# Routing with the third and fourth turn ahead, 64-column logits, and part of the marks on ScalarE

### What does this kernel compute?

```python
def _L0_ffn_ref(x, Wg, w1, w2):               # x is the layer norm of the tokens
    xr = x.reshape(-1, d)                     # 4096 tokens of 128
    C = (S + E - 1) // E                      # 16 experts, 256 places each
    gate = softmax(xr @ Wg, axis=-1)
    idx = argmax(gate, axis=1)
    gates_s = take_along_axis(gate, idx[:, None], axis=1)[:, 0]
    onehot = one_hot(idx, E)
    loc = sum((cumsum(onehot, axis=0) - 1) * onehot, axis=1)
    valid = loc < C
    dispatched[idx, minimum(loc, C)] = xr     # then cut to the first C places
    h = relu(einsum('ecm,emf->ecf', dispatched, w1))
    expert_out = einsum('ecf,efm->ecm', h, w2)
    combined = expert_out[idx, minimum(loc, C - 1)] * (gates_s * valid)[:, None]

x = x + 0.5 * ffn(layernorm(x))
x = x + attn(layernorm(x))
x = x + 0.5 * ffn(layernorm(x))
```

### Which lines change?

Three edits. The centred gate weights are kept in four equal copies side by side, and a logits matmul of the first routing streams all four: it writes 64 columns, of which the next tile's matmul overwrites the last 48 (the last tile's spill over into columns that the count starts anew). PE's order is changed: turn 2 goes ahead of count 0, turn 3 ahead of count 1, and logits 3 ahead of table 0. And of the eight marks per group three (in the last group two) go to ACT, behind its fourth copy and weight load: ACT computes the square of the distance between place number and place, and then one Relu of 1 minus that over all its tiles, which is 1 where the two are equal and 0 elsewhere. DVE marks the other five (six). The table waits for both.

```diff
+COPIES = 4
+SCALAR_MARKS = (3, 3, 3, 2)
...
-        wg_centred = sb("wg_centred", [P, EXPERTS], F32)
+        wg_centred = sb("wg_centred", [P, COPIES, EXPERTS], F32)
...
-            nc.vector.tensor_tensor(wg_centred[:, :], wg_sb[:, :], psum[:, 7, 0:EXPERTS], ALU.subtract
+            nc.vector.tensor_tensor(wg_centred[:, :, :], wg_sb[:, :].unsqueeze(1).broadcast_to([P, COPIES, EXPERTS]),
+                                    psum[:, 7, 0:EXPERTS].unsqueeze(1).broadcast_to([P, COPIES, EXPERTS]), ALU.subtract
                                     ).then_inc(wg_ready, 1)
...
-                i = nc.tensor.matmul(psum[:, 4 + g % 2, t * EXPERTS:(t + 1) * EXPERTS],
-                                     x_t[g % 2][:, t * P:(t + 1) * P], wg_centred[:, :], start=True, stop=True)
+                i = nc.tensor.matmul(psum[:, 4 + g % 2, t * EXPERTS:(t + COPIES) * EXPERTS],
+                                     x_t[g % 2][:, t * P:(t + 1) * P],
+                                     wg_centred[:, :, :].rearrange("p n e -> p (n e)"), start=True, stop=True)
...
-            for t in range(GROUP):
+            for t in range(GROUP - SCALAR_MARKS[g]):
                 i = nc.vector.tensor_scalar(marks[g % 2][:, t, :], place_iota[:, :],
                                             all_loc[:, g * GROUP + t:g * GROUP + t + 1], None, ALU.is_equal)
             i.then_inc(places_marked, 1)
+
+        def mark_last_places(act, g):
+
+            first = GROUP - SCALAR_MARKS[g]
+            act.wait_ge(all_loc_ready, g + 1)
+            if g >= 2:
+                act.wait_ge(table_placed, g - 1)
+            for t in range(first, GROUP):
+                i = nc.scalar.activation(marks[g % 2][:, t, :], place_iota[:, :], ACT.Square, scale=-1.0,
+                                         bias=all_loc[:, g * GROUP + t:g * GROUP + t + 1])
+            i.then_inc(distances_squared, 1)
+            act.wait_ge(distances_squared, g + 1)
+            nc.scalar.activation(marks[g % 2][:, first:, :], marks[g % 2][:, first:, :], ACT.Relu, scale=-1.0,
+                                 bias=v_ring[:, 0, 0, 0, HEAD_DIM:HEAD_DIM + 1]).then_inc(last_places_marked, 1)
...
             pe.wait_ge(places_marked, g + 1)
+            pe.wait_ge(last_places_marked, g + 1)
             pe.wait_ge(rhs_ready, g + 1)
...
                 load_w2(act, g)
+            act.wait_ge(ring_cleared, 2)
+            act.wait_ge(iotas_ready, 2)
+            for g in range(GROUPS):
+                mark_last_places(act, g)
             act_experts(act, 0)
...
             group_logits(pe, 1)
+            turn_group(pe, 2)
             count_group(pe, 0)
-            turn_group(pe, 2)
+            turn_group(pe, 3)
             count_group(pe, 1)
             group_logits(pe, 2)
-            turn_group(pe, 3)
+            group_logits(pe, 3)
             add_to_table(pe, 0)
-            group_logits(pe, 3)
             count_group(pe, 2)
```

More of the change, by code:

```diff
@@ L208, in macaron_block_kernel @@
         places_marked = sem("places_marked")
+        distances_squared = sem("distances_squared")
+        last_places_marked = sem("last_places_marked")
         table_placed = sem("table_placed")
@@ L641, in gate_logits @@
                 i = nc.tensor.matmul(psum[:, bank, t * EXPERTS:(t + 1) * EXPERTS], xn_t[:, s % 2, t * P:(t + 1) * P],
-                                     wg_centred[:, :], start=True, stop=True)
+                                     wg_centred[:, 0, :], start=True, stop=True)
             i.then_inc(logits_ready, 1)
```

### What did one profiled run look like?

How to read it: one execution, slowest core, us unless ns; L and a number is a source line. 1 busy time by engine, 2 the same in 40 slices (tenths; PEclk the granted TensorE clock), 3 DMA queues, 4 the chain that set the end, 5 groups by cost and what they waited for, 6 DMA issues and landing times.

```text
span 647.3 us, 13279 instructions
## 1 busy us (share of the span) xinstructions
PE 578.0 (89%) x4973; PEld 308.8 (48%) x4973; DVE 442.5 (68%) x949; ACT 366.0 (57%) x503; POOL 396.1 (61%) x630
## 2 busy tenths in 40 slices
PE   4869749989889999999999999989989799899991
PEld 4858649967322323333333323323323233689991
DVE  5645524246979888988988988978988690246651
ACT  2104313201258888888887887877877689135550
POOL 1147758254886677789888888855732514227773
PEclk9579988989779999999999999999999899999997
DMA  9504695314222142152152162151141100124430
GB/s 273 193 25 107 188 203 147 109 32 160 91 79 83 44 155 85 59 165 92 52 176 81 44 198 71 33 175 54 40 159 50 42 19 6 33 69 145 137 95 22
DMA packets 62098, 64.60 MB, mean 100 GB/s; under 512 B 8438, under 2 KB 46095, under 8 KB 62034
## 3 DMA queue, kind: packets, MB, share of 16 engines
q1 hardware_dynamic: 49897, 47.82, 24.2%
q10 hardware_dynamic: 8041, 7.75, 4.7%
q0 software_dynamic: 4096, 8.18, 4.5%
HBM read 37.04 MB, written 23.66 MB: 94 GB/s over the span
## 4 chain that ended last, share of the span: by engine, by line
PE 65%; POOL 5%; issue 4%; ACT 4%; DVE 3%; SPq 2%; DMA 1%; POOLq 0%; DVEq 0%
PE psum L1472 19%; PE psum L1449 11%; PE psum L1381 9%; PE psum L828 6%; PE psum L808 6%; PE psum L344 4%; ACT probs L1458 3%; PE psum L1245 3%; DVE neg_max L1393 2%; POOL prep_xn L1203 2%; PE psum L641 1%; PE psum L1261 1%; PE psum L1487 1%; PE psum L800 1%; ACT out_t L1481 1%
## 5 line engine op out<-in xcount | busy, mean ns | idle before, releaser
L1393 DVE TENSOR_REDUCE neg_max<-psum 128x2 f32<-128x1024 f32 x256 | 305.2, 1220 | 53.0 <-PE psum L1381 39.0
L1458 ACT ACTIVATE probs<-psum 128x1024 f32<-128x1024 f32 x256 | 260.9, 1025 | 73.2 <-PE psum L1449 63.9
L1472 PE MATMUL psum<-probs,v_ring 128*32 128x256 f32 x2048 | 166.9, 399 | 2.0 <-ACT probs L1458 1.3
L1381 PE MATMUL psum<-k_ring,q_ring 48*128 48x512 bf16 x512 | 100.8, 392 | 9.5 <-ACT probs L1458 7.2
L1449 PE MATMUL psum<-q_ring,k_ring 51*128 51x512 bf16 x512 | 101.5, 393 | 5.4 <-DVE neg_max L1393 3.8
L1449 PEld LDWEIGHTS psum<-q_ring,k_ring 51*128 51x128 bf16 x512 | 24.6, 93 | 114.5 <-issue 68.0
L1472 PEld LDWEIGHTS psum<-probs,v_ring 128*32 128x32 f32 x2048 | 40.8, 109 | 67.7 <-issue 53.0
L828 PE MATMUL psum<-w_sb,hidden 128*128 128x128 f32 x512 | 67.4, 277 | 0.0
L828 PEld LDWEIGHTS psum<-w_sb,hidden 128*128 128x128 f32 x512 | 65.1, 194 | 1.6
L808 PE MATMUL psum<-slot_xn_t,w_ring 128*128 128x256 f32 x256 | 62.5, 388 | 0.9 <-ACT slot_xn_t L836 0.9
L840 ACT ACTIVATE hidden<-psum 128x512 f32<-128x512 f32 x64 | 38.2, 597 | 44.0 <-PE psum L808 23.2
(11 more groups left out here) (182 smaller groups left out, 619.9 us busy)
## 6 DMA issues: line engine op xcount, KB each, us to landing
w_ring<-w SPq DMA_DIRECT2D x32, 256.0 KB
q_ring<-qk_rows SPq DMA_DIRECT2D x64, 96.0 KB
k_ring<-qk_rows SPq DMA_DIRECT2D x62, 96.0 KB
qk_rows<-parts SPq DMA_DIRECT2D x15, 384.0 KB
qk_rows<-parts SPq DMA_DIRECT2D x15, 256.0 KB
proj<-proj SPq DMA_DIRECT2D x48, 64.0 KB, 1.9
slots<-empty ACTq DMA_DIRECT2D x1, 2336.0 KB
slot_rows<-slots SPq DMA_DIRECT2D x16, 146.0 KB
```

What stands on the lines that cost most here:

```text
L1381: i = nc.tensor.matmul(psum[:, ring_bank(("max", q, j)) + par, :], q_ring[rows, g, pair, tile * P:(tile + 1) * P], k_ring[rows, g, pair, : ...
L1393: nc.vector.tensor_reduce(neg_max[:, q % 2, :, j], psum[:, bank:bank + 2, :], AX.X, ALU.max, negate=True).then_inc(max_used, 1)
L1458: nc.scalar.activation(probs[:, tile, 2 * pair:2 * pair + 2, :], psum[:, bank:bank + 2, :], ACT.Exp, scale=SCALE).then_inc(scores_used, 1)
L1472: i = nc.tensor.matmul(psum[32 * head:32 * head + 32, BENCH["weighed", pair], columns], v_ring[:, q % QUADS, tile, head, :], probs[:, tile ...
```

### What were the times without the change?

| | us |
|---|---|
| median of 3 runs | 648.86 (648.57, 648.86, 657.68) |
| profiled execution | 649.17, its span 647.3 |
| busy: PE / DVE / ACT / POOL | 578.0 / 442.5 / 366.0 / 396.1 |
| PE's share of the chain that ended last | 65% |
| mean granted clock of PE | 0.945 |

### Faster or slower?

Run time went down by 1.4%.

Six runs of the changed kernel gave a median of **643.3 us** (639.55 to 647.45); six of the kernel before, the three known to the forecast among them, 651.44 (648.57 to 657.68). The ratio is 0.986, 95% interval [0.981, 0.991]. 643.4 was forecast, but from a median of 648.86 for the kernel before: as a ratio, 0.85% was forecast and 1.4% measured. The near-equality of 643.3 and 643.4 is partly the luck of the first three runs of before.

The account below looks back on a forecast made before the run. The routing stage was taken as bound by PE's array until 29.87 us, then by VectorE. Last tables -6.3 and filler +0.8 make -5.5; 649.17 - 5.5 - 0.31 = 643.4 us, range 641.5 to 648.9.

Parts of the forecast that it names:

- What bounded the kernel: Routing stage, 14.5 to 37 us: the array limits until 29.87, VectorE after it; VectorE idles 4.90 us before group 3's choose.
- 64 columns in place of 16: Routing logits on PE: four times the columns keep the clock up, 0.11 us a pass instead of 0.22.
- PE's new order: PE in routing: turn 2 ends at 17.1, logits 2 run 19.4 to 21.2, logits 3 to 23.0, held by neither copies nor carry.
- VectorE's sum: VectorE in routing: last mark ends at 30.0 instead of 36.99, 7.0 us earlier: 4.90 of idle and 2.2 of marks.
- ScalarE's marks: ScalarE in routing: 2.35 us a group, last 1.67, group 0 from 19.8; last tables at 30.75 for 37.05, -6.3 us.
- The filler: 48 matmuls before the first turn of slots: start at 31.3, take 8.05 us, end 0.9 late; +0.8 us.
- The clock falling as now: Rival in routing: the copies do nothing for the clock, last tables at 36.7, gain 0.3, total 648.6; chance 0.15.
- Turns not holding the clock: Rival in routing: clock falls over turn 2 to count 1, logits 2 and 3 take 3.60 each; 646.1; chance 0.1.
- ScalarE slower than priced: Rival in routing: each table waits for ScalarE's marks, 644.9 by the upper bound; chance 0.08.
- The filler running cold: Rival at the filler: it runs without the clock rising, leaving the kernel slower than before; chance 0.04.
- Everything behind keeps its distance: After routing: reading the table, gather, first turn of slots and everything later keep their distances from the table.
- The total: Whole kernel: -6.3 + 0.8 = -5.5 us, giving 643.4 against a median of 648.86.

Follow-up runs that it names:

- unedited kernel: The kernel before, unchanged, run again beside itself: ratio 1.003 [0.999, 1.007]; in its profile the last table matmuls started at 35.10 us.
- the pair with equal starts: Changed kernel with 22 early idle matmuls, fourth weight load moved later and filler of 40, with four copies (0.983) and with one (0.988), against the kernel before.
- the early matmuls: 22 matmuls computing nothing on PE while it waits for its first data; added alone to the kernel before: ratio 0.994 [0.990, 0.998].
- the second set: The changed kernel run once more, unaltered, against the kernel before: ratio 0.988 [0.984, 0.993], last tables at 30.94 us.
- the narrow run of the pair: Changed kernel with one copy of the gate's weights, 22 early idle matmuls, fourth weight load moved later and filler of 40, against the kernel before: 0.988 [0.983, 0.993].
- the filler of 40: Changed kernel with the fourth weight load behind ScalarE's marks of group 1 and 40 filler matmuls for 48, against the kernel before: ratio 0.990 [0.982, 0.997].

### Why was the prediction right, and where it was not?

*What bounded the kernel*: right. The 4.90 us of VectorE's idleness went, and the stage became VectorE's and then ScalarE's.

*64 columns in place of 16*: right. No row of before shows the forecast's 0.11 us a pass at 64 columns; the runs showed 0.11 to 0.12 in each of the four groups, 16 passes of 64 columns in 1.98 us with all marks on VectorE against 16 of 16 columns in 1.96 (unedited kernel, logits 2), both at a granted 1.00. The clock held with them, and the pair with equal starts shows that the width does it. In one profile of seven, where PE waited 0.52 us between the logits of groups 2 and 3, the clock fell all the same. But the step took for granted that the clock rises by the first logits. Without the early matmuls it rose at 11.4 to 13.1 us in eight profiles, at 20.7, 24.7 and 44.8 in three, and in one of these 32 passes of 64 columns at 0.22 us each did not raise it. And its worth was tied to the order: 1.8 us in the new one.

*PE's new order*: it cost nothing (turn 2 took 1.04 us and count 0 behind it 0.63; place 0 started at 17.50, with no wait for the count). Its use was not where I had put it: it keeps logits 3 from waiting for a table that ScalarE makes late.

*VectorE's sum*: right to 0.4 us, in part by luck; the two waits for counts (0.98 together) were missed, and partly made up by a place 0 that began 0.33 earlier than forecast. So is the closeness at the last tables (30.88 for 30.75).

*ScalarE's marks*: prices right (three Squares 1.30 for 1.38, Relus 0.94 and 0.72 for 0.91 and 0.69; no second load of ScalarE's tables). Their start was the step that failed: 22.2 for 19.8. The prediction lets the marks follow the fourth copy at once and gives the issue of the weight load between them no time; issued 1.7 us behind the third, the fourth held ScalarE's queue for 3.39 us. It reached the last tables only as 0.7 us (13.38 behind place 0 with it, 12.65 without).

*The filler*: +0.8 was forecast; the turn came 0.7 behind its rows (7.80 us of filler, predicted 8.05; the prediction's 5.3 and 2.75 count one matmul too many, 25 at 0.22 and 23 at 0.11 come to 8.0; the profile has 21 matmuls in 4.00 us at a granted 0.50 and 24 in 2.40 at 1.00, 0.19 and 0.10 each), and ScalarE's copy another 0.6 behind that, unforeseen. The first expert's matmul was 5.1 earlier where 5.5 was forecast; 4.2 in the second set.

*The rivals.* The clock falling as now, behind the first logits: did not happen with four copies where it had risen by then. Turns not holding the clock: refuted. It stayed at 1.00 through turns 2 and 3, in the narrow run of the pair it rose again at 18.3, while PE turned and counted, and with the filler of 40 it first rose at 11.4, ahead of the first logits at 11.52. ScalarE slower than priced: no. The filler running cold: no, the clock rose 4.9 us after its start.

*Everything behind keeps its distance*: not within the differences between executions. Against the profile of before, the lead went from 5.1 us at the first expert to 9.6 at the first maxima and 4.1 at the last, in the second set from 4.2 to 6.1 and 1.8, and two executions of the kernel before drifted apart by 4.3 over the same maxima. So no single execution shows the forecast's 5.5 at the end.

*The total*: 5.5 us was forecast for the change and 9.2 and 7.6 measured (1.41% of 651.44, 1.16% of 653.5, the median of the executions kept), with intervals of some 3 us to each side. The stage gives 6.2 at the tables and 4.2 to 5.1 at the first expert. Executions of the kernel before that start with a late clock could be part of the gap: with a rise at 44.8 the last tables of the kernel with four copies alone came at 40.05. The mean granted clock may hint at how many there are, since 1.00 is printed until the first rise, also over slow passes (35 in 6.80 us in that profile): its mean is 0.957, that of the profile of before, with a rise at 13.1, 0.945, though rises at 20.7 and 24.7 came with 0.949 and 0.948. With the early matmuls none of ten executions of the kernel before has a mean above 0.948, and beside them without, seven of seventeen have 0.959 to 0.968, with a median of 657.9 us against 655.0 for the other ten. That those seven rose late is inferred, and the changed kernel can start late too: how much of the gap this fills stays open.

### What carries over to other kernels?

When a stage of small matmuls lies on the path, look at the granted clock ahead of the instruction counts: a moving operand four times as wide was free here (16 passes in 1.98 us for 1.96), and with it the granted clock stayed at 1.00 through the logits of group 3 in six profiles of seven. ScalarE's marks started behind all that its queue held, the issue of a transfer (3.39 us) included: look through the queue of an idle engine before handing it work, and don't put what waits for that work in front of work that others need. Compare variants by landmarks in the stage where totals differ by less than executions do.

### What did the runs show of the hardware that I had not expected?

- The granted clock of 1.00 that these profiles print ahead of the first recorded change is no reading: sixteen turns took 3.65 us there, and 1.94 behind the early matmuls.
- Issuing a 1 MB load from ScalarE took 0.7 to 2.1 us when the one before was 4 us back or more, and 0.8 to 3.8 us when it was 1.3 to 1.8 us back (0.8 in the one case between, at 2.5); ScalarE's next instruction waited for the issue.
- ScalarE's copy of the first turn of slots started 0.5 us behind the turn in the six profiles where the turn began 0.06 us behind its rows, and 0.9 to 1.7 behind it in seven of the eight where the filler of 48 held the turn back by 0.2 us or more (0.42 in the eighth, with the old order). The cause is open.
- With the early matmuls, four copies and a filler of 40, PE was idle 1.32 us ahead of the first turn, and from 39.0 to 42.2 the first experts ran at 0.50. That the one caused the other is not shown: 0.88 us of idleness in the narrow run was followed by no such stretch.
